# Attention of a transformer block: scores two steps ahead, two narrow value groups back to back, row-maximum products placed by a table, and the last norm's transposes moved

## The diff under test

It scores two steps of the next unit ahead of the loop's end where it scored three, so the body of the loop starts at step 2. The value groups of steps 2 and 10 (256 columns) are held back one step and issued right before those of steps 3 and 11 (128 columns). A step has now three places for ring items (after the first scores, after the second, after the values), filled by a table of counts where a proportional rule dealt them to two places. In the middle stage the transposes of the last norm come after two more projections, the first ring items one projection later, four at a time, and five of them move from the last projections to between the first scores.

```diff
-AHEAD = 3
+AHEAD = 2
+HELD = (STEPS_C0 - 2, NSTEP - 2)
...
+RED_PLACES = ((2, 1, 0), (2, 0, 1), (1, 2, 1), (2, 1, 0), (2, 1, 2), (0, 2, 2),
+              (0, 3, 2), (0, 1, 1), (2, 1, 0), (1, 0, 1), (1, 2, 1), (0, 0, 0))
+OTHERS = {(3, 2): [("ot", 0, 0, 0)], (5, 2): [("mt", 0, 0, 0)], (11, 2): [("ot", 1, 0, 0), ("mt", 1, 0, 0)]}
...
-RINGS_QK = {8: (0, 3), 9: (3, 6), 10: (6, 9), 11: (9, NA)}
+RINGS_QK = {9: (0, 4), 10: (4, 8), 11: (8, NA)}
...
-RINGS_LATE = {12: (20, 22, 25), 13: (25, 27, 30), 14: (30, 32, 35), 15: (35, 37, len(FIRST_ITEMS) - 1)}
+RINGS_LATE = {12: (20, 22, 24), 13: (24, 26, 28), 14: (28, 30, 32), 15: (32, 33, 34)}
+RINGS_SCORES = ((34, 37), (37, 39))
...
                 for p in range(2):
                     scores(s, s, p, 0, 0)
+                first_rings(*RINGS_SCORES[s])
                 if s > 0:
                     values(s - 1, s - 1, 0, 0)
...
                 project(4 * n)
                 project(4 * n + 1)
+                if n == 1:
+                    norm_transposes("FF", NC - 1, GATE_BANKS)
                 project(4 * n + 2)
                 project_values(2 * n)
                 project(4 * n + 3)
                 project_values(2 * n + 1)
-                if n == 0:
-                    norm_transposes("FF", NC - 1, GATE_BANKS)
...
-                    for p in range(2):
-                        scores(step, s, p, par if here else 1 - par, unit if here else unit + 1)
-                        for item in (items[:len(items) - len(items) // 2], items[len(items) - len(items) // 2:])[p]:
+                    for place in range(3):
+                        if place < 2:
+                            scores(step, s, place, par if here else 1 - par, unit if here else unit + 1)
+                        else:
+                            for back in (2, 1):
+                                done = (s - back) % NSTEP
+                                if (done in HELD) == (back == 2):
+                                    was_here = t - back < NSTEP - AHEAD
+                                    values(step - back, done, par if was_here else 1 - par,
+                                           unit if was_here else unit + 1)
+                        for item in BODY[t][place]:
...
-                    was_here = t - 1 < NSTEP - AHEAD
-                    values(step - 1, (s - 1) % NSTEP, par if was_here else 1 - par, unit if was_here else unit + 1)
```

More of the change, by code:

```diff
@@ L100, in loop_wait @@
         eng.nop(nofuse=True)
+RED_PLACES = ((2, 1, 0), (2, 0, 1), (1, 2, 1), (2, 1, 0), (2, 1, 2), (0, 2, 2),
+              (0, 3, 2), (0, 1, 1), (2, 1, 0), (1, 0, 1), (1, 2, 1), (0, 0, 0))
+OTHERS = {(3, 2): [("ot", 0, 0, 0)], (5, 2): [("mt", 0, 0, 0)], (11, 2): [("ot", 1, 0, 0), ("mt", 1, 0, 0)]}
 def body_plan():
[L107 to L121, removed]
+    reds, slots = iter(RED_A + RED_B), []
+    for t, counts in enumerate(RED_PLACES):
+        places = [[next(reds) for _ in range(n)] for n in counts]
+        for (at, place), items in OTHERS.items():
+            if at == t:
+                places[place] += items
+        slots.append(places)
+    assert next(reds, None) is None
     return slots
 BODY = body_plan()
-BODY_ITEMS = [it for s in BODY for it in s]
+BODY_ITEMS = [it for s in BODY for place in s for it in place]
 FIRST_ITEMS = RED_A + RED_B[:12] + [("mt", 0, 0, 0)] + RED_B[12:] + [("mt", 1, 0, 0)]
@@ L739, in values, with first_rings @@
                 last.then_inc(pv_done, 1)
+            def first_rings(start, end):
+                for n in range(start, end):
+                    ring_item(FIRST_ITEMS[n], (n + 2) % RING, n - 2 if n >= RING else None, 0, 0, None)
             def first_scores(s):
@@ L746, in first_scores @@
                     scores(s, s, p, 0, 0)
+                first_rings(*RINGS_SCORES[s])
                 if s > 0:
                     values(s - 1, s - 1, 0, 0)
-            def first_rings(start, end):
-                for n in range(start, end):
-                    ring_item(FIRST_ITEMS[n], (n + 2) % RING, n - 2 if n >= RING else None, 0, 0, None)
             for n in range(2):
@@ L761, in _ @@
                 project_values(2 * n + 1)
-                if n == 0:
-                    norm_transposes("FF", NC - 1, GATE_BANKS)
             for k in range(RED_BEGIN, LATE):
                 project(k)
-                if k == RED_BEGIN:
+                if k == min(RINGS_QK):
                     pe.wait_ge(const_cut, 3)
                     pe.wait_ge(stack_in[0][0], 16 * HALF_LOADS)
-                first_rings(*RINGS_QK[k])
+                if k in RINGS_QK:
+                    first_rings(*RINGS_QK[k])
                 if k >= LATE - 2:
@@ L807, in body @@
                     here = t < NSTEP - AHEAD
-                    items = BODY[t] if not last else [i for i in BODY[t] if i[0] == "ot"]
                     if last and t == AT_SLOT:
@@ L815, in body @@
                         norm_transposes("OUT", 0, FREE_BANKS)
-                    for p in range(2):
-                        scores(step, s, p, par if here else 1 - par, unit if here else unit + 1)
-                        for item in (items[:len(items) - len(items) // 2], items[len(items) - len(items) // 2:])[p]:
+                    for place in range(3):
[9 more added lines that the diff above has]
+                        for item in BODY[t][place]:
+                            if last and item[0] != "ot":
+                                continue
                             if item == RED_B[0]:
                                 pe.wait_ge(stack_in[1 - par][1], visit * (16 * HALF_LOADS))
[L821 to L825, removed]
+                            ring_item(item, pos % RING if not last else 0, ring0 + pos - (RING - 1 if not last else 0),
+                                      unit + 1, 1 - par, unit)
                             pos += 1
-                    was_here = t - 1 < NSTEP - AHEAD
-                    values(step - 1, (s - 1) % NSTEP, par if was_here else 1 - par, unit if was_here else unit + 1)
                 if last:
@@ L834, in body @@
                     up(NC * NH, 0, 0)
-                    values(UNITS * NSTEP - 1, NSTEP - 1, par, unit)
+                    for s in (NSTEP - 2, NSTEP - 1):
+                        values(UNITS * NSTEP - NSTEP + s, s, par, unit)
                     ring_item(("ot", 1, 0, 0), 1, ring0 + pos, unit, par, unit)
@@ L1007, in _ @@
             middle_part(3)
-            fill_hi("FF", NC - 1, GATE_BANKS)
             for k in range(4, LATE):
@@ L1012, in _ @@
                     middle_part(k - 1)
+                if k == 5:
+                    fill_hi("FF", NC - 1, GATE_BANKS)
             middle_part(LATE - 1)
@@ L1364, in _ @@
             values_in(1)
-            fill_lo("FF", NC - 1, GATE_BANKS)
             for k in range(4, RED_BEGIN):
                 remainder(k)
+                if k == 5:
+                    fill_lo("FF", NC - 1, GATE_BANKS)
                 if k >= RED_BEGIN - 2:
@@ L1371, in _ @@
             for k in range(RED_BEGIN, LATE):
-                a, b = RINGS_QK[k]
-                first_rings(a, a + 1)
+                if k in RINGS_QK:
+                    first_rings(RINGS_QK[k][0], RINGS_QK[k][0] + 1)
                 remainder(k)
-                first_rings(a + 1, b)
+                if k in RINGS_QK:
+                    first_rings(RINGS_QK[k][0] + 1, RINGS_QK[k][1])
                 if k >= LATE - 2:
@@ L1386, in _ @@
                 first_rings(b, end)
+            for start, end in RINGS_SCORES:
+                first_rings(start, end)
             first_rings(NFIRST - 1, NFIRST)
```

## The program it belongs to

```python
def ffn(x):                       # W1, W3: 1024 x 256, W2: 256 x 1024
    return fwht(silu(x @ W1.T) * (x @ W3.T)) @ W2.T

def attention(x):
    k, q, v = split(x @ Wqkv + bqkv)                   # 16 heads of 16
    scores = einsum('bsnh,btnh->bnst', k, q) / 4
    scores = triu(scores) + -10000.0 * tril(ones, k=-1)
    attn = softmax(scores, axis=2)
    return einsum('bnkq,bknh->bqnh', attn, v) @ Wo + bo

x = x + 0.5 * ffn(layernorm(x))
x = x + attention(layernorm(x))
x = x + 0.5 * ffn(layernorm(x))
```

## Baseline

| | |
|---|---|
| time, median of 3 runs | 618.66 us (618.59 to 619.07) |
| the profiled execution | 618.91 us, span 617.2 us |
| TensorE busy | 594.5 us, 96% |
| VectorE, ScalarE, GpSimd busy | 408.7, 291.9, 145.3 us |
| chain that ended last | TensorE 87%, VectorE 6%, ScalarE 2%, no visible cause 2% |
| one unit of attention in the steady part | 30.35 us (value groups that start at 274.14 and 304.49 us) |
| TensorE and VectorE busy from 290 to 320 us | 29.82 and 25.10 of 30 us |

### Profiler output for the unedited kernel

The page is one execution under the profiler, slowest core; times in us unless marked ns, Lnnn a source line. Parts: engine busy times, 40 slices in busy tenths (PEclk is TensorE's granted clock), DMA queues, the critical chain, the costliest instruction groups (busy, mean ns, idle before and its releaser), DMA issues.

```text
span 617.2 us, 11638 instructions
## 1 busy us (share of the span) xinstructions
PE 594.5 (96%) x3890; PEld 401.5 (65%) x3890; DVE 408.7 (66%) x795; ACT 291.9 (47%) x440; POOL 145.3 (24%) x229
## 2 busy tenths in 40 slices
PE   9999999999799989999999999999999999999996
PEld 4778888888677533434343434343537889898885
DVE  6775665663769767888788888888643653546433
ACT  4533333323453656566666666665574332333231
POOL 1054100000355641424242414242420100100000
PEclk9999999999999989999999999999999999999999
DMA  8400000000277232212020202020000000000101
GB/s 297 151 2 1 1 0 0 1 1 1 64 204 193 53 96 61 78 28 79 26 77 26 77 26 77 26 53 2 2 0 1 2 33 2 2 34 0 35 0 35
DMA packets 26482, 28.53 MB, mean 46 GB/s; under 512 B 4176, under 2 KB 23632, under 8 KB 26448
## 3 DMA queue, kind: packets, MB, share of 16 engines
q1 hardware_dynamic: 26448, 28.08, 15.9%
HBM read 19.48 MB, written 8.39 MB: 45 GB/s over the span
## 4 chain that ended last, share of the span: by engine, by line
PE 87%; DVE 6%; ACT 2%; issue 2%; DMA 1%; POOL 1%; SPq 0%; DVEq 0%; POOLq 0%
PE bank L508 28%; PE pair L523 14%; PE bank L735 12%; PE pair L720 11%; PE bank L693 10%; PE pair L648 2%; PE bank L699 2%; DVE mp L1320 2%; PE pair L467 2%; PE pair L495 1%; PE bank L708 1%; ACT probs L1032 1%; PE bank L676 1%; PE bank L679 1%; POOL stage L1482 1%
## 5 line engine op out<-in xcount | busy, mean ns | idle before, releaser
L1320 DVE TENSOR_REDUCE mp<-bank 128x1 f32<-128x512 f32 (+3 forms) x304 | 182.2, 655 | 40.1 <-PE bank L699 23.7
L508 PE MATMUL bank<-xt,w 128*128 128x512 f32 (+1 forms) x768 | 187.8, 393 | 1.0 <-DVE w L1169 0.7
L1032 ACT ACTIVATE probs<-pair 128x1024 f32<-128x1024 f32 (+1 forms) x192 | 150.1, 813 | 72.4 <-PE pair L720 71.3
L508 PEld LDWEIGHTS bank<-xt,w 128*128 128x128 f32 x768 | 140.1, 188 | 29.4 <-DVE w L1169 1.1
L523 PE MATMUL pair<-w,uh 128*128 128x256 f32 x512 | 102.4, 283 | 1.6 <-DVE ul L1180 1.6
L693 PE MATMUL bank<-ks,qs 96*128 96x512 bf16 (+3 forms) x384 | 99.0, 327 | 2.3 <-DMA ks<-parts 1.1
L720 PE MATMUL pair<-qs,ks 99*128 99x512 bf16 (+3 forms) x384 | 93.9, 329 | 1.4 <-ACT probs L1032 1.3
L897 ACT CAST uh<-u 128x512 fp32r<-128x512 f32 x64 | 39.7, 620 | 110.8 <-DVE u L1175 100.7
L1175 DVE TENSOR_TENSOR u<-u,bank 128x512 f32<-128x512 f32 x64 | 43.8, 684 | 69.9 <-PE bank L508 69.2
L523 PEld LDWEIGHTS pair<-w,uh 128*128 128x128 f32 x512 | 83.8, 191 | 4.5 <-DVE ul L1180 2.0
L735 PE MATMUL bank<-probs,vg 128*32 128x512 f32 (+3 forms) x768 | 83.0, 504 | 2.2 <-ACT probs L1032 2.0
(11 more groups left out here) (126 smaller groups left out, 507.1 us busy)
## 6 DMA issues: line engine op xcount, KB each, us to landing
parts<-stage SPq DMA_DIRECT2D x32, 192.0 KB, 2.7
qs<-parts SPq DMA_DIRECT2D x16, 192.0 KB, 2.9
qs<-parts SPq DMA_DIRECT2D x48, 64.0 KB, 2.7
ks<-parts SPq DMA_DIRECT2D x16, 192.0 KB, 3.0
ks<-parts SPq DMA_DIRECT2D x48, 64.0 KB, 2.6
x<-in_x SPq DMA_DIRECT2D x4, 512.0 KB, 9.2
out_tokens<-x SPq DMA_DIRECT2D x4, 512.0 KB, 3.0
w_raw<-in_w2t SPq DMA_DIRECT2D x1, 1024.0 KB, 7.2
```

The lines of the kernel that those rows point to most:

```text
L508: last = nc.tensor.matmul(ps[hc % 2][:], w[:, wp, d, hc * P:(hc + 1) * P], xt[:, bass.ds(c, 1), xp, d, :].rearrange("p o t -> p (o t)"), s ...
L1032: nc.scalar.activation(probs[:, s % RING, 2 * p:2 * p + 2, 0:CH - q0], ps_s[p][:, :, 0:CH - q0], ACT.Exp, scale=SCALE).then_inc(p_done, 1)
L1320: nc.vector.reduce_max(mp[:, at:at + heads], src[:, 0:heads * n].rearrange("p (h n) -> p h n", n=n), AX.X).then_inc(ring_free, 1)
```

## On the chip

New time over old: 1.0024, so close to no change.

| | before | after |
|---|---|---|
| time, median of 22 runs each | 618.95 us | 620.25 us |
| ratio (95% interval) | | 1.0024 (1.0017 to 1.003) |
| span of the profiled execution | 617.2 us | 619.4 us |
| TensorE busy | 594.5 us | 591.1 us |
| one unit of attention, mean of four in the steady part | 30.35 us | 30.84 us |

The kernel became 0.24% slower. TensorE is busy 3.4 us less and yet the span is 2.2 us longer: it waits more. The profiled execution took 621.09 us, 0.84 us above the median of the changed kernel.

A forecast was written before the change was run, and what follows sets the result against it. TensorE was taken to bound every stage touched, busy 96% of the span. Savings of 3 (narrow groups, ring items), 3 (middle stage) and 1.8 us (attention start) sum to 7.8 us: 618.66 - 7.8 = 610.9 us, range 607 to 615.5.

The forecast's parts named there:

- narrow value groups and ring items: Attention units: pairing value groups saves 16 x 0.13 = 2.1 us; with short gaps and better spread of ring items, 3 us.
- the middle stage: Middle stage: TensorE's waits of 2.39 us (last norm) and 1.07 us (loaded keys) both go, saving 3 us net.
- the start of the attention: Ahead of first value group: 1.61 us wait plus 1.7 us from the lowered clock; 1.8 of 3.3 us counted as saved.
- "mt" one step earlier will wait: Start of the attention: "mt" waits behind VectorE's last reductions and the cutting, so only 1.8 of 3.3 us is counted.
- The way to the other side: Each unit: TensorE stands 1 us more for a free bank, attention start gives nothing; about 621 us; chance of slower 0.04.

## Afterwards

### Why the prediction was wrong

The prediction was 610.9 us, 7.8 us faster; measured were 620.25 us against 618.95 us, 1.3 us slower, outside its range of 607 to 615.5 us. It named three savings (narrow value groups and ring items, the middle stage, the start of the attention) and one cost, that the transposes of the maxima ("mt") come a step sooner and will wait.

**The step that failed: the start of the loop at step 2 was counted only by its effect on "mt".** The sum had no term for work on other engines that is placed by position in the loop. ScalarE takes a small exponential "et" (of the masked keys' share, 128x32 elements) at position 1, and GpSimd makes its input at position 0. With the loop starting a step sooner both came a step sooner, and "et" stood ahead of the exponentials of the narrowest step, of 128 columns. ScalarE stands 1.67 us for GpSimd there, and TensorE then 0.79 us for ScalarE, where before the profile showed no such wait. This is the main cause of the measured outcome: with those two pieces alone moved back to their old steps, the changed kernel takes 614.1 us (ratio 0.9926 to before), 0.98% or about 6.1 us less, and one unit 29.96 us in place of 30.84 us. Of these 0.88 us the listed waits of TensorE give about 0.7 us: over four units they are 4.2 us in the changed kernel (3.2 us of them for ScalarE, 0.3 us for GpSimd's mask) and 1.4 us after the move. The rest is in shorter gaps or inside the records. Over the seven bodies the move gives 6.98 us in the profiles. The first body gives 1.81 us of it, 0.93 us more than the 0.88 us of a steady body: the profiled execution of the changed kernel had a granted clock of 0.73 from 221 to 226 us, the one with the move 1.00. Without that part, about 6 us are left, as in the medians.

The Trainium skill, in Trainium Architecture — The Big Picture, section "Inside one NeuronCore", says that each engine has its own instruction stream and that they meet only through semaphores. The trace agrees: ScalarE stood 1.67 us for GpSimd's result, and only through the exponentials that ScalarE then made late did this reach TensorE, as a wait of 0.79 us behind work whose lines the diff does not change.

**Narrow value groups and ring items: 3 us predicted; that size is met only with "et" in its place, and by luck.** With "et" moved back, a unit takes 29.96 us against 30.35 us before, 0.39 us less, 3.1 us over eight. The fixed cost of 0.13 us was read rightly: two value groups in one row hold TensorE 0.79 us, where apart they hold it 0.57 and 0.35 us. The Trainium skill, in TensorEngine Tiling (Array Packing), section "Key Properties", says that a change of tiling mode drains TensorE. The trace is in keeping with it, with 0.13 us less for two groups side by side, but no run here shows that the drain is what was saved. This 0.13 us, taken sixteen times, was 2.1 us of the term; the 0.9 us on top for short gaps and the spread of the ring items had no row behind it. Pairing the groups alone, in the kernel before, made it slower (621.09 against 618.54 us, a unit 30.80 us). With "et" in place, the start at step 2 and the table, but no pairs, a unit took 30.36 us, as before; with the start and the pairs, but the ring items dealt by the old counts, 30.97 us. Taken out of the kernel with "et" moved back, the pairs are worth 0.40 us in a unit and the table 1.01 us. The prediction treated them as terms that add.

**Middle stage and start of the attention: 4.8 us predicted (3 and 1.8), 2.7 us measured.** With the new middle stage and first ring items alone, the kernel took 615.88 us in place of 618.54 us. The mis-sized term is the 3 us of the middle. The two waits of 2.39 and 1.07 us went as forecast, but the work of VectorE was in the same order behind them, and TensorE stood 1.71 us for the copy of the values instead; the last projection started 1.0 us sooner in that run (212.53 against 213.50 us) and 0.6 us sooner in the changed kernel (212.90 us). A wait that is removed is worth what the next wait behind it leaves. The start of the attention gave its part: 1.02 us of waiting ahead of the first values in place of 1.61 us, and then 2.32 us for the same three groups that had taken 3.90 us at a granted clock of 0.66, as the clock stayed at 1.00. These 1.58 us are near the 1.7 us that the prediction took for the clock. But the clock does not hold in every execution: the profiled one of the changed kernel, with the same 1.02 us of waiting, had 0.73 from 221 to 226 us.

**"mt" one step earlier will wait: right, but the sum looked at one end of the loop only.** TensorE waits 0.65 us there. One set of scores (0.54 us) and one value group (0.78 us) no longer stand ahead of the first "mt", yet it starts only 0.23 us sooner than with the new middle stage alone (222.62 against 222.85 us). The tail, behind the last "mt", has this step more and takes 2.2 us more than there (180.41 against 178.18 us), and that cost stays when "et" is moved back (180.42 us); the listed waits of TensorE in it are 4.6 us in place of 3.1 us. The two ends together cost 2.0 us. The forecast had kept back 1.5 of 3.3 us for the first end and had nothing for the tail.

**The way to the other side was told wrongly too.** It was a wait of TensorE for banks that VectorE, with the ring items of the table, frees late: 1 us a unit, to 621 us. The size of the loss was near by luck: TensorE waited for ScalarE, and the table is what carried the gain once "et" was moved back.

The parts add up in the profiled spans: the new middle stage -3.0 us (617.2 to 614.2, 1.6 us of it the clock), pairs, table and start with "et" in place -3.8 us in the seven bodies (213.17 to 209.39), the ends +2.0 us, "et" too early +7.0 us, of which 0.9 us is the clock of one execution: +2.2 us, which is 617.2 to 619.4 us. The medians differ by 1.3 us only: sixteen of the 22 executions of the changed kernel had a mean clock of 0.998 or more and took 620.00 to 620.65 us, the profiled one was at 0.997 and took 621.09 us.

### What to carry to other kernels

When a loop's start is shifted against the steps that it runs, list everything on every engine that is placed by a loop position rather than by a step, and say for each at which step it now stands; the diff does not show it. A slow chain between two side engines (here 1.67 us) costs nothing beside a long step and 0.8 us beside a short one, so look at which step it lands on. Changes that shorten a step and changes that fill it are to be tried together and taken out one at a time from the whole: the paired value groups alone cost 2.5 us here, and taking either the pairs or the table out of the best kernel cost it 0.40 or 1.01 us in a unit.

### What the runs showed that was not expected

- Pairing two narrow value groups saves 0.13 us by the timeline, and yet its worth in a unit with two pairs went from -0.45 us to +0.40 us with the order around it.
- With no value group held back and "et" left early, the values of one step waited 0.71 us for a mask that stood behind a product (1.09 us) and a copy (0.61 us) on GpSimd; with that work one position later this wait was gone, and a unit took 30.36 us in place of 31.34 us. GpSimd is busy 23% of the span of the changed kernel, and its order still held TensorE.
- From 221 to 226 us the granted clock was 0.66 before, 0.73 in the changed kernel, and 1.00 both with the middle stage alone and with "et" moved. The last and the changed kernel have the same order up to there, with TensorE busy 2.64 and 2.63 of the 4 us before, and of the changed kernel's 22 executions sixteen had a mean clock of 0.998 or more, six a lower one. The two groups differ by about 0.9 us. What decides stays open.
